# The reciprocal root of five plain layer normalisations, moved from ScalarE and VectorE to a power on GpSimd

**Profile.** One profiled execution on the slowest core, in us unless ns is written; L12 is line 12 of the kernel. 1 busy time (PEld: TensorE's weight loads), 2 busy tenths in 40 slices (PEclk: granted clock), 3 DMA queues, 4 the chain that ended last, 5 costly groups with the idle time before them and its releaser, 6 DMA issues. The chain is left out here.

```text
span 4370.8 us, 74197 instructions
## 1 busy us (share of the span) xinstructions
PE 3814.5 (87%) x30090; PEld 1341.0 (31%) x30090; DVE 3399.6 (78%) x3578; ACT 2662.2 (61%) x4843; POOL 404.6 (9%) x316
## 2 busy tenths in 40 slices
PE   5888886678888968799999999999889788888889
PEld 2222223222222322233333333333244322222243
DVE  6999993399999627698898898888421399999455
ACT  2999995149999922244444444444433369999734
POOL 1000000000000006000000000000012200000035
PEclk6999997779999978799999999999889879999989
DMA  2000000020000011000000000000021100000021
GB/s 65 2 5 5 2 5 4 31 48 2 5 5 5 4 37 26 1 6 6 6 11 6 6 11 6 6 9 8 11 80 36 38 15 5 2 5 5 4 75 42
DMA packets 54765, 71.25 MB, mean 16 GB/s; under 512 B 20608, under 2 KB 32528, under 8 KB 53776
## 3 DMA queue, kind: packets, MB, share of 16 engines
q1 hardware_dynamic: 53856, 65.40, 5.6%
q10 hardware_dynamic: 576, 1.18, 0.1%
HBM read 55.41 MB, written 8.00 MB: 15 GB/s over the span
## 5 line engine op out<-in xcount | busy, mean ns | idle before, releaser
L777 DVE TENSOR_REDUCE att_tile_max<-psum 128x2 f32<-128x1024 f32 x1536 | 1745.7, 1213 | 39.4 <-PE psum L625 39.1
L761 ACT ACTIVATE att_probs<-psum 128x512 f32<-128x512 f32 x3072 | 1630.8, 597 | 112.7 <-PE psum L637 76.7
L656 PE MATMUL psum<-att_probs,v_ext 128*32 128x256 f32 x12288 | 984.3, 393 | 29.1 <-ACT att_o_sb L746 29.1
L1268 ACT ACTIVATE att_probs<-psum,exp_scale 128x512 f32<-128x512 f32 x1024 | 620.4, 689 | 572.7 <-PE psum L1165 572.7
L625 PE MATMUL psum<-k_all,q_all 24*128 24x512 f16 x3072 | 626.8, 405 | 247.3 <-DVE att_tile_max L777 186.2
L1287 DVE TENSOR_REDUCE att_tile_max<-psum 128x2 f32<-128x1024 f32 x512 | 627.1, 1225 | 189.2 <-PE psum L1146 180.8
L637 PE MATMUL psum<-q_all,k_all 26*128 26x512 f16 x3072 | 675.8, 388 | 3.7
L1316 DVE TENSOR_TENSOR att_sums<-att_sums,att_probs 128x1024 f32<-128x1024 f32 x448 | 559.2, 1251 | 22.0 <-ACT att_probs L1268 22.0
L1182 PE MATMUL psum<-att_probs,att_v_all 128*64 128x512 f32 x2048 | 495.5, 605 | 0.0
L625 PEld LDWEIGHTS psum<-k_all,q_all 24*128 24x128 f16 x3072 | 145.6, 91 | 930.0 <-DVE att_tile_max L777 841.8
L656 PEld LDWEIGHTS psum<-att_probs,v_ext 128*32 128x32 f32 x12288 | 244.7, 108 | 381.0 <-issue 313.9
(11 more groups left out here) (315 smaller groups left out, 2875.7 us busy)
## 6 DMA issues: line engine op xcount, KB each, us to landing
moe_gate<-gates_dram SPq DMA_DIRECT2D x64, 256.0 KB, 3.3
att_inverse_all<-inv SPq DMA_DIRECT2D x64, 128.0 KB, 2.9
moe_w<-in_l_w SPq DMA_DIRECT2D x24, 256.0 KB, 5.8
k_all<-k SPq DMA_DIRECT2D x36, 96.0 KB
q_all<-q SPq DMA_DIRECT2D x36, 96.0 KB
k<-proj_parts SPq DMA_DIRECT2D x12, 256.0 KB, 2.1
q<-proj_parts SPq DMA_DIRECT2D x12, 256.0 KB, 2.5
att_inverse_all<-inv SPq DMA_DIRECT2D x36, 64.0 KB
```

What stands on the lines that cost most here:

```text
L656: mm = nc.tensor.matmul(psum[32 * j:32 * j + 32, O_BANK, at], v_ext[:, kt, 4 * g + j, :], probs[:, 4 * (s % SLOTS) + j, at], start=kt == 0 ...
L761: nc.scalar.activation(probs[:, 4 * (s % SLOTS) + j, :], psum[:, bank(("score", s, j)), :], ACT.Exp, scale=float(8 ** -0.5) / HALF_SCALE * ...
L777: nc.vector.tensor_reduce(tile_max[:, (p // TT) % 2, j0:j0 + 2, i // CH, i % CH], psum[:, 2 * (n % 2):2 * (n % 2) + 2, :], AX.X, ALU.max). ...
L1268: nc.scalar.activation(probs[:, 4 * (s % SLOTS) + j, :], psum[:, bank(("score", s, j)), :], ACT.Exp, scale=exp_scale).then_inc(ring_taken, 1)
```

**Old kernel.**

| what | value |
|---|---|
| time before, median of 2 runs | 4373.55 us (4370.78 to 4376.31) |
| profiled execution: its own time / its span | 4373.22 us / 4370.8 us |
| mean granted TensorE clock | 0.937 of full speed |
| busy: PE, DVE, ACT, POOL | 3814.5, 3399.6, 2662.2, 404.6 us |
| ScalarE table loads on the root's line | 5, 1283 ns each |

**Reference program.**

```python
def _layernorm(x, axis=-1, eps=1e-05):
    m = jnp.mean(x, axis=axis, keepdims=True)
    v = jnp.var(x, axis=axis, keepdims=True)
    return (x - m) / jnp.sqrt(v + eps)
...
x = x + _L0_attn_ref(_layernorm(x, axis=-1), ...)
x = x + _L0_ffn_ref(_layernorm(x, axis=-1), ...)
# ... the same for L1, L2 and L3
```

**Patch.** In `normalise`, VectorE adds eps to the variances, one half after the other, and GpSimd raises each half to the power of a tile that holds -0.5. ScalarE's root, its bias column and VectorE's reciprocals are gone. GpSimd had no part in this stage before.

```diff
-        eps_col = sb("eps_col", [P, 1])
-        eps_set = sem("eps_set")
+        minus_half = sb("minus_half", [P, CW // 2])
+        exponent_set = sem("exponent_set")
...
-            act.wait_ge(eps_set, 1)
-            act.wait_ge(var_ready, CH)
-            nc.scalar.activation(spread[:, :], psum[:, VAR_BANK, :], ACT.Sqrt,
-                                 bias=eps_col[:, :]).then_inc(spread_ready, 1)
...
-            nc.vector.memset(eps_col[:, :], eps).then_inc(eps_set, 1)
...
-            dve.wait_ge(spread_ready, 1)
+            dve.wait_ge(var_ready, CH)
             for k in range(2):
-                nc.vector.reciprocal(scale[:, half(k)], spread[:, half(k)]).then_inc(scale_ready, 1)
+                nc.vector.tensor_scalar(spread[:, half(k)], psum[:, VAR_BANK, half(k)], eps, None,
+                                        ALU.add).then_inc(spread_ready, 1)
...
+        @block.gpsimd
+        def _(pool):
+            nc.gpsimd.memset(minus_half[:, :], -0.5).then_inc(exponent_set, 1)
+            pool.wait_ge(exponent_set, 1)
+            for k in range(2):
+                pool.wait_ge(spread_ready, k + 1)
+                nc.gpsimd.tensor_tensor(scale[:, half(k)], spread[:, half(k)], minus_half[:, :],
+                                        ALU.pow).then_inc(scale_ready, 1)
```

**After the run.** Change in run time: +8.8%.

The kernel became slower: 4757.15 us (4756.5 to 4757.79, 2 runs) against 4373.55 us, a ratio of 1.0879 with a 95% interval of 1.0852 to 1.0905. The profiled execution took 4756.5 us with a span of 4754.6 us, 383.8 us longer than the span before. GpSimd's busy time rose from 404.6 to 818.6 us; the mean granted clock of TensorE fell from 0.937 to 0.900.

What follows compares the result with a forecast made beforehand. The prediction took each of the five plain normalisations as a serial chain between barriers that bounds the kernel. It summed 4373.55 + 1.8 (chains) + 3.85 (table loads) to about 4379 us, range 4361 to 4455.

Steps and rivals of the forecast that it cites:

- the price of the power: GpSimd's power in each normalisation: some five times an ordinary operation's 0.64 us per half, so T near 3.2 us.
- The form of the sum: Each normalisation: TensorE ends at 0.5 + T + 5.3 us while T is under 2.65, beyond that 0.5 + 2T + 2.65.
- The term of 2.65: TensorE's matmuls that spread one half of the scale in each normalisation: about 2.65 us per half.
- the 9.2: Time in us at which TensorE ended in each normalisation before the change, against which the new chain was set.
- The break-even near T = 3 us: Power duration per half at which each normalisation would neither gain nor lose: T near 3 us.
- The rival: Power in the normalisations twenty times an ordinary operation, T near 13: +104 us with the loads, about 4477 us; slower chance 0.13.
- The table loads: ScalarE's Sqrt table loaded later, on the path in two fresh narrow projections and the wide one: 3 x 1.28 = 3.85 us.
- The gain that was to be had: Five normalisation chains with the power at an ordinary GpSimd operation's price, 0.64 us per half: 13.8 us saved in all.
- 5.3 us for the spreading matmuls: TensorE's spreading of the scale over both halves in each normalisation, taken as 5.3 us after the change too.

**Why the prediction was wrong.**

**The main cause: a power on GpSimd takes 41.2 us for 256 columns, and it is on the path twice in each of five stages.** With a multiplication in its place and nothing else altered the kernel took 4347.7 us instead of 4757.2.

**The step that failed** was the price of the power: "I estimate a power ... at some five times it: T near 3.2", where T is the time in us of one power over half of the 512 columns. Nothing in the trace before priced a power, and the estimate multiplied the time of an ordinary GpSimd operation (0.64 us for half of 512 columns) by a guess. Measured were 41.2 us, 13 times the estimate. By the column the factor is about 75: an ordinary operation takes 0.726 us for 256 columns and 1.276 for 512, which makes 2.1 ns per column; the power takes 160.

**The form of the sum held.** It let TensorE end 0.5 + 2T + 2.65 us after the variances (an addition, two powers in a row, the matmuls of the second half), against 9.2 before. With the measured T this is 85.6, so 76.4 more per stage and 382 in all; the stretches that hold the change grew by 386.4 and the span by 383.8. The term of 2.65 was about 1 us short in each stage: behind the long wait the second half's matmuls took 3.69 to 3.78 us. Against that, the 9.2 had been 10.3 in two of the five stages before. The break-even near T = 3 us was useful all the same, and the power lies far beyond it.

**The rival named the right cause with too small a size.** The prediction gave a chance of 0.13 to a kernel slower by over 2%, and its case for that was a power of T near 13, which would cost 104 us. The range ended at 4455 us, which is T near 10.8, only some seventeen times the ordinary operation. An operation that no row had shown deserved a far wider range upwards.

**The table loads came back in number, but not in time.** Before the change ScalarE loaded its table for the square root inside the normalisation; the prediction charged 3 x 1.28 = 3.85 us for loading it in the next stages instead. All four attention stages do load it there, but behind ScalarE's square and ahead of its wait, and the time from the stage's first transfer to its root did not grow in any of them (10.82 us before and after in layer 0). This term measured nothing. In the normalisation before, the load had come behind the wait for the variances, on the path. The code there has two waits in a row ahead of the root, and the projection has one. Other loads of the trace before fall the same way: behind two waits in a row, as in the three router normalisations and the two MLPs, the load came after the wait, and with a single wait, as at 779.54 us for a root at 785.5, ahead of it. The number of waits was not varied by itself, so it is not shown that it decides.

**The gain that was to be had was underrated.** The prediction gave 13.8 us for a power at the price of an ordinary operation. With a multiplication in the power's place, 0.73 us long, the kernel gained 25.2. The sum had kept 5.3 us for the spreading matmuls; behind the shorter wait TensorE's granted clock stayed at 1.00, and they took 3.69 us in every stage instead of 5.1 to 6.4, which makes 9.9 us.

**What to carry to other kernels.**

Before a function moves to another engine, find a row for that very operation on that engine; the same instruction form with a simpler operation says nothing of its price (here 2.1 against 160 ns per column). Work out the break-even duration first, and where the price is unknown, let the upper end of the range follow from the factor by which it may be wrong, not from a middle guess. The power's cost went with columns (82.1 us for 512, 41.2 for 256) and not with partitions (41.2 us on one as on 128), so numbers spread over more partitions and fewer columns should be cheaper (the 2048 variances here lie in 512 columns, each on 32 partitions; another layout was not tried).

**What the hardware showed beside this.**

*GpSimd's lanes.* The power took 41.22 us on one partition and 41.23 on 128. The Trainium skill, "GPSIMD Engine Reference", section "Performance versus the Vector engine", describes the engine as eight cores that are each 16 wide; the two durations agree with that.

*TensorE's clock behind short and long waits.* Each of these rows gives a stretch of the span and its length in us, then the busy time (and count of instructions) of TensorE, its weight loads, VectorE, ScalarE and GpSimd, then the granted clock as a share of full speed, and last the share and rate of the transfers. First the kernel before, where TensorE waited 4.0 us and then spread the scale:

```profile
1607.18:1611.13 3.95, 0.00 (x1) 0.03 (x1) 1.90 (x2) 1.97 (x2) 0.00 (x0) 0.98 0.00 0
1611.13:1616.42 5.29, 5.29 (x16) 4.08 (x16) 4.23 (x8) 0.00 (x0) 0.00 (x0) 0.69 0.00 0
```

Then the kernel with the multiplication, where it waited 1.5 us:

```profile
1592.70:1594.20 1.50, 0.02 (x2) 0.05 (x1) 0.76 (x2) 0.00 (x0) 0.89 (x2) 1.00 0.00 0
1594.20:1598.00 3.80, 3.67 (x16) 2.91 (x16) 2.97 (x8) 0.00 (x0) 0.52 (x1) 1.00 0.00 0
```

And the kernel after, during the second power and the matmuls behind it:

```profile
1882.14:1919.50 37.36, 0.00 (x0) 0.00 (x0) 0.42 (x1) 0.00 (x0) 37.31 (x1) 0.54 0.00 0
1919.50:1923.28 3.78, 3.69 (x8) 2.52 (x8) 1.31 (x4) 0.00 (x0) 0.00 (x0) 0.54 0.00 0
```

The same sixteen matmul records take 3.69 us at full clock (2.4 GHz), and eight of them take 3.69 us at about half (1.2 GHz). The 5.29 us before are a mixture: the clock was still at 0.98 on average in the wait, at 0.50 from the first matmul (1611.13 us) to 1614.00, and back at 1.00 from 1615.00. In all five stages the wait of 4.0 us before the change was followed by matmuls at a mean clock of 0.57 to 0.72, and the wait of 1.5 to 1.8 us with the multiplication by matmuls at 1.00. So the wait that the change was to shorten had a second price in the matmuls behind it, some 1.4 to 2.7 us per stage. The Trainium skill, "TensorE: Matmul & The Clock Gate", section "Part 1: The HAM clock gate (the "warmup" mystery)", says that the reduced clock is the default and that activity lifts it; the granted clock of about half during the 37 us of waiting agrees.

Only the exponent -0.5, held in a tile, and only GpSimd were run; whether another exponent, another form of the instruction or a power on VectorE is cheaper stays open. The five inputs of different layers all took 41.23 to 41.25 us.
